# Four graph attention layers on one core: a layer's last four tiles in units of 2, 2 instead of 2, 1, 1

## The chip, the cores and the metric

The kernel runs on one core of a Trainium2 chip. The core has TensorE (PE in the trace, its weight loads PEld), VectorE (DVE), ScalarE (ACT), GpSimd (POOL) and SyncE (SP), each with an instruction stream of its own; they meet only at semaphores. The metric is device time in microseconds (us), where less is better. The kernel before was timed at a median of 2705.72 us over three runs (2704.97 to 2707.47).

## The reference, cut to what matters

Four graph attention layers run over 8192 nodes with 128 features and one random adjacency matrix, which is sparse and whose first nodes have by far the most neighbours. For each layer:

```python
h = relu(layernorm(x))                  # per node
H = h @ W                               # 8192 x 128
e = leaky_relu(s_src[:, None] + s_dst[None, :])   # s_*: H @ a, per node
e = where(adj > 0, e, -huge)
x = x + softmax(e, axis=1) @ H          # layers 0, 1
# layer 2: weights under 1e-4 dropped, scaled by the degree; x + elu(H + ...)
# layer 3: four heads of 32 features, each with its own softmax; x + elu(...)
```

A layer needs the table H of all nodes before the first neighbour of the first node can be read. So the end of one layer and the start of the next are a barrier.

## The kernel before, in words

**First stage (up to about 860 us).** The adjacency matrix is read once and turned into lists of edges. The 8192 nodes are 64 tiles of 128 rows. The edges of a tile lie in chunks of 128; tile 0 has 34 chunks, later ones fewer, and every tile from 46 on has 3, so a layer has 333 chunks. The change does not touch this stage.

**The four layers.** A layer is a run over units (`GROUPING`, L193). A unit is a group of neighbouring tiles that every engine handles in one go: tiles 0 to 7 alone, then pairs, then groups of four (12 chunks at the end), and last `[60, 61]`, `[62]`, `[63]` with 6, 3 and 3 chunks. That makes 28 units, numbered 0 to 27; below they are called U0 to U27. For one unit:

- GpSimd gathers the rows of the table that the unit's edges point to, one indirect DMA for each chunk (L995). It runs ahead as far as a ring of rows in SBUF has room, and starts a layer when all 16 parts of the table and its mean row are written (`s_table`).
- SyncE streams in the unit's two 0/1 matrices, `turned` and `owners` (L826, L829), two units ahead. Those of the next layer's hub, U0, with 34 chunks, are issued at the last unit but one, and wait there until the last unit is weighed. It also writes the finished parts of the next layer's table (L786; one for each four tiles, a quad) and in layer 3 the output (L834).
- VectorE spreads scores by slot (`by_place`, L1699 or L1707), finds the row maxima and their shift (`row_shift`, L1745 to L1760), forms the edge scores (L1771 to L1779) and, one unit later, multiplies the gathered rows by their weights (`weigh`, L1836). Two units later it divides by the sums (`combine_rows`, L1843 and L1856, L1859 or L1849). In layers 2 and 3 `elu_rows` follows (L1867, L1870).
- ScalarE widens `turned` to fp32 (L1383), takes exponentials (L1408, L1409), and does three passes of elu (L1398, L1399, L1401).
- TensorE does `place` (L1119, L1124), `spread` (L1136), in layer 2 `sum_weights` and `spread_least` (L1147, L1158), and `sum_rows` (L1177), the fp32 product of the widened matrix with the weighed rows. One fp32 matmul is two records in the trace. The sums are cut in three parts that stand between the other steps of the next unit.

**The nodes for the next layer.** When a quad's four tiles are combined, its rows go through layernorm (L592, L597, L605, L607, L615), a transpose (L625), a relu (L634), the product with W (L644), a copy to `hs` (L661), and a split of the scores in bf16 parts (L653, L678 to L696). The split of quad 14 is done one unit after its copy. Quad 15, which is tiles 60 to 63, is complete only after the last unit; its whole chain lies between the last unit and the next layer.

**Order.** Each engine's program is written out by hand as a loop over `NU + 2` steps per layer. In step u VectorE does: by_place(u), combine(u-2), weigh(u-1), row_shift(u), elu(u-2), layernorm statistics of a quad that ended with u-2, edge scores(u), normalising that quad, and the split of a quad that ended with u-3. TensorE does: place(u), sums(u-1) first part, spread(u), sums(u-1) second part, transposes of a quad, sums(u-1) third part, product of a quad. The order is strict on each engine, so a unit adds a full step on every engine.

## Time and profile before

| | |
|---|---|
| profiled execution, its own time | 2707.06 us |
| span of that execution | 2705.6 us |
| median of the three timed runs | 2705.72 us |
| mean granted TensorE clock | 0.757 |
| PE busy, DVE busy | 1413.3 us (52%), 1715.0 us (63%) |
| ACT busy, POOL busy | 989.1 us (37%), 1693.8 us (63%) |
| DMA | 498.37 MB, mean 184 GB/s |

The profile is one execution. Busy time counts an engine's instructions; idle is what is left, and the profile names what ended it. The chain of work that ended last is followed back from the end; what an engine does outside that chain costs nothing. The four layers end at about 1310, 1766, 2242 and 2705 us of the span; the end of a layer is a stretch (36.6, 42.5 and 56.1 us long ahead of layers 1, 2 and 3) in which GpSimd has issued all gathers of the layer and waits for the next table.

### The profile page before, as it was taken

To read this page: it belongs to the slowest core of one execution; us is meant where nothing else is said; L and a number is where in the kernel's file an instruction comes from. 1 tells how busy PE (TensorE), PEld (TensorE's weight loads), DVE (VectorE), ACT (ScalarE), POOL (GpSimd) and SP (SyncE) were. 2 spreads that over 40 slices of the span, in tenths; PEclk is the share of its full clock that TensorE was granted. 3 is DMA by queue.
4 is the path that set the end of the run, shared out by engine and by line. 5 is a ranking of instruction groups with operands and counts; after the bars stand their busy time and mean duration, and the time that the engine had idled before them with its cause. 6 is when DMAs were issued, how large, how long until landed. Compare 5 with 4: busy or idle time off the path is not lost.

```text
span 2705.6 us, 59822 instructions
## 1 busy us (share of the span) xinstructions
PE 1413.3 (52%) x23450; PEld 1301.3 (48%) x23450; DVE 1715.0 (63%) x5458; ACT 989.1 (37%) x2125; POOL 1693.8 (63%) x2145
## 2 busy tenths in 40 slices
PE   0266555444443355456345455626776865456445
PEld 0265544444442254456245445626776764355345
DVE  6978899999996244446234445715665774566456
ACT  5467788888884011122111112201222230112122
POOL 2176665545445777776477777467777726577774
PEclk9999999999999966667566666656555556767676
DMA  8679999999994344344344444334353423435343
GB/s 291 243 286 368 365 385 401 397 401 385 405 402 176 88 118 124 93 128 99 84 123 107 117 111 110 87 75 127 102 134 99 123 55 93 109 97 146 104 128 83
DMA packets 168848, 498.37 MB, mean 184 GB/s; under 512 B 32712, under 2 KB 103616, under 8 KB 151152
## 3 DMA queue, kind: packets, MB, share of 16 engines
q1 hardware_dynamic: 121360, 404.83, 40.8%
q0 software_dynamic: 47200, 89.64, 15.3%
q8 instruction: 187, 3.06, 0.5%
q14 instruction: 101, 0.83, 0.1%
HBM read 450.01 MB, written 44.34 MB: 183 GB/s over the span
## 4 chain that ended last, share of the span: by engine, by line
POOL 47%; issue 18%; DVE 12%; PE 9%; DMA 7%; ACT 6%; SPq 1%; DVEq 0%; ACTq 0%; POOLq 0%
POOL arena L995 43%; DVE arena L1601 6%; ACT arena L1305 4%; DMA owner_dram<-arena 4%; PE AG L1040 3%; DMA arena<-in_adj 2%; PE AG L1177 2%; PE PT L1040 2%; POOL arena L941 2%; POOL arena L961 1%; DVE arena L1836 1%; DMA arena<-table,columns 1%; PE HN L644 1%; DVE stats L592 0%; DVE arena L1575 0%
## 5 line engine op out<-in xcount | busy, mean ns | idle before, releaser
L995 POOL DMA_INDIRECT arena<-table,columns x1332 | 1256.8, 944 | 567.4 <-issue 411.1
L1601 DVE FIND_INDEX8 arena<-ones,arena 128x8 uint32<-128x136 bf16 (+15 forms) x592 | 635.5, 1080 | 0.0
L1177 PE MATMUL AG<-arena 128*128 128x129 f32 (+2 forms) x2664 | 554.4, 379 | 103.0 <-DVE arena L1836 102.1
L1177 PEld LDWEIGHTS AG<-arena 128*128 128x128 f32 x2664 | 495.9, 280 | 113.4 <-DVE arena L1836 113.0
L1305 ACT ACTIVATE arena<-arena 128x896 bf16<-128x896 int32 (+17 forms) x656 | 511.5, 862 | 51.6 <-DMA arena<-in_adj 40.0
L1119 PE MATMUL D<-slot_mask,ident_b 128*128 128x16 bf16 (+3 forms) x252 | 48.7, 193 | 495.4 <-issue 407.7
L1699 DVE TENSOR_TENSOR arena<-PT,arena 128x768 bf16<-128x768 f32 (+10 forms) x81 | 75.1, 927 | 355.5 <-DMA arena<-table,columns 355.5
L961 POOL TENSOR_SCALAR arena<-iota_row,arena 128x128 bf16<-128x128 f32 x333 | 194.3, 601 | 160.8 <-DMA owner_dram<-arena 156.3
L1119 PEld LDWEIGHTS D<-slot_mask,ident_b 128*128 128x128 bf16 x252 | 27.4, 109 | 509.7 <-issue 421.9
L1383 ACT ACTIVATE arena<-arena 128x1536 f32<-128x1536 bf16 (+6 forms) x120 | 166.1, 1387 | 244.9 <-PE AG L1177 244.9
L1040 PE MATMUL AG<-arena 128*128 128x3 bf16 x5960 | 171.2, 167 | 81.5 <-issue 47.4
L1040 PEld LDWEIGHTS AG<-arena 128*128 128x128 bf16 x5960 | 166.4, 105 | 93.5 <-issue 49.3
L941 POOL TENSOR_SCALAR arena<-arena,first 128x544 bf16<-128x544 f32 (+9 forms) x63 | 119.7, 1900 | 131.6 <-ACT first L1321 131.6
L1836 DVE TENSOR_TENSOR arena<-arena,PT 128x1536 f32<-128x1536 f32 (+7 forms) x112 | 194.0, 1733 | 1.0
L1707 DVE TENSOR_TENSOR arena<-PT,arena 128x1024 bf16<-128x1024 f32 (+10 forms) x81 | 90.9, 1177 | 119.3 <-DMA arena<-table,columns 119.3
L1408 ACT ACTIVATE PT<-arena 128x12 f32<-128x12 f32 (+14 forms) x84 | 16.2, 193 | 409.2 <-DVE arena L1779 408.1
L1124 PE MATMUL D<-arena 128*128 128x16 bf16 (+3 forms) x3588 | 151.4, 196 | 0.0
L605 ACT ACTIVATE logv<-mv,eps 128x4 f32<-128x4 f32 x64 | 19.1, 298 | 352.2 <-DVE mv L597 352.2
L1136 PEld LDWEIGHTS D<-hs,arena 128*128 128x128 bf16 x3996 | 119.7, 103 | 50.8 <-DVE hs L1760 42.0
L1124 PEld LDWEIGHTS D<-arena 128*128 128x128 bf16 x3588 | 141.6, 109 | 1.1
L1136 PE MATMUL D<-hs,arena 128*128 128x2 bf16 (+1 forms) x3996 | 123.6, 166 | 32.4 <-DVE hs L1760 32.0
L1724 DVE CUSTOM_DVE_ANT_0 arena<-D,arena 128x512 f32<-128x512 f32 (+1 forms) x63 | 41.3, 662 | 154.3 <-PE D L1110 147.0
(176 smaller groups left out, 2276.4 us busy)
## 6 DMA issues: line engine op xcount, KB each, us to landing
arena<-in_adj SPq DMA_DIRECT2D x128, 2048.0 KB, 11.1
arena<-table,columns POOLq DMA_INDIRECT x1332, 2.6
table<-hs SPq DMA_DIRECT2D x48, 270.0 KB
arena<-turned_dram SPq DMA_DIRECT2D x20, 512.0 KB
arena<-owner_dram SPq DMA_DIRECT2D x20, 512.0 KB
arena<-turned_dram SPq DMA_DIRECT2D x24, 384.0 KB
arena<-owner_dram SPq DMA_DIRECT2D x24, 384.0 KB
arena<-turned_dram SPq DMA_DIRECT2D x24, 320.0 KB
```

Source lines behind the costliest of these rows:

```text
L941: pool.tensor_scalar(onehot[:, piece.item % 2, 0:wide], slot_numbers[:, HUB_SHIFT - SHIFT:HUB_SHIFT - SHIFT + wide], first[:, piece.item:p ...
L961: op = pool.tensor_scalar(turned_st[:, b % 2, c * P:(c + 1) * P], iota_row[:, :], listed_of(PIECES[j])[:, blk.chunk - PIECES[j].at + c, 2: ...
L995: pool.indirect_dma_start(out=rows[0:n, c, :], out_offset=None, in_=tables[l], in_offset=bass.IndirectOffsetOnAxis(ap=columns[0:n, unit.ch ...
L1040: op = nc.tensor.matmul(region[:, c, :], mark[:, at:at + P], of[:, k, :], start=k == 0, stop=k == n - 1)
L1124: op = nc.tensor.matmul(into, turned_chunk(l, unit, c), keyed[:, at:at + nh * K], start=False, stop=c == last and j == 2)
L1136: op = nc.tensor.matmul(into[:, c * 2 * nh:(c + 1) * 2 * nh], owner_chunk(l, unit, c), hs_parts[:, t, at:at + 2 * nh], start=j == 0, stop= ...
L1177: op = nc.tensor.matmul(AG[:, 256 * (t % 4):256 * (t % 4) + wide], turned32[n % 2][:, (c - first) * P:(c - first + 1) * P], rows[:, c, 0:w ...
L1305: op = nc.scalar.activation(into[:, at:at + wide], held[:, lo:lo + wide], ACT.Sign)
L1383: nc.scalar.activation(turned32[n % 2][:, 0:len(cs) * P], turned[:, at:at + len(cs) * P], ACT.Copy)\
L1601: op = nc.vector.max_index(where[:, i % 2, r, :], ones[:, 0:8], flags[i % 2][:, places[r]:places[r] + bounds[r + 1] - bounds[r] + 8])
L1707: op = nc.vector.tensor_tensor(keyed[:, j * C * nh * K:(j + 1) * C * nh * K].rearrange("p (c h k) -> p c h k", h=nh, k=K), place.unsqueeze ...
L1836: nc.vector.tensor_tensor(by_head, by_head, weights, ALU.mult).then_inc(s_weighted, 1)
```

## The change

Only the list of units changes. Its last two entries, `[62]` and `[63]`, become one entry `[62, 63]`, so a layer has 27 units and 26 is the last; it is called U26' here. The 333 gathers per layer stay as they are, and so do their order, the ring places of their rows and the arithmetic.

```diff
-GROUPING = [[t] for t in range(8)] + [[t, t + 1] for t in range(8, 24, 2)] + [list(range(t, t + 4)) for t in range(24, 60, 4)] + [[60, 61], [62], [63]]
+GROUPING = [[t] for t in range(8)] + [[t, t + 1] for t in range(8, 24, 2)] + [list(range(t, t + 4)) for t in range(24, 60, 4)] + [[60, 61], [62, 63]]
 UNITS = [Unit(u, tiles) for u, tiles in enumerate(GROUPING)]
 NU = len(UNITS)
```

TensorE at the end of layer 0, before, from the transposes (L625) of quad 14 on (`z` is a quad's normalised rows, `AG` the sums, `D` a bank for scores; here a fp32 matmul is one row):

```order
L625 MATMUL ZT<-ident,z 128x128 x4
L1177 MATMUL AG<-arena 128x129 x2
L644 MATMUL HN<-wext,z_t 128x130 x2
L644 MATMUL ZT<-wext,z_t 128x130 x2
L1119 MATMUL D<-slot_mask,ident_b 128x16
L1124 MATMUL D<-arena 128x16 x9
L1136 MATMUL D<-hs,arena 128x2 x9
L1177 MATMUL AG<-arena 128x129 x6
L625 MATMUL ZT<-ident,z 128x128 x4
```

And the same place now:

```order
L625 MATMUL ZT<-ident,z 128x128 x4
L1177 MATMUL AG<-arena 128x129 x2
L644 MATMUL HN<-wext,z_t 128x130 x2
L644 MATMUL ZT<-wext,z_t 128x130 x2
L1177 MATMUL AG<-arena 128x129 x6
L625 MATMUL ZT<-ident,z 128x128 x4
```

Place and spread of the last tile (L1119, L1124, L1136) have moved one step up, into the step of tile 62. The six matmuls of the sums of tiles 62 and 63 were three and three, with that spread and a wait for VectorE between them; they are now one run. They stand right behind the product of quad 14.

VectorE at the end of layer 0, before, from the split of quad 14 on (L653 to L696, `node_rest` is what the split leaves):

```order
L653 TENSOR_TENSOR z_total<-z_total,z_sum 128x1
L687 CAST hs<-hs 128x4x2
L690 TENSOR_TENSOR node_rest<-hs 128x4x2
L693 CAST hs<-node_rest 128x4x2
L696 TENSOR_TENSOR hs<-node_rest,hs 128x4x2
L1843 RECIPROCAL arena<-AG 128x1
L1856 SCALAR_TENSOR_TENSOR xs<-AG,arena,xs 128x128
L1836 TENSOR_TENSOR arena<-arena,PT 128x3x128
L1843 RECIPROCAL arena<-AG 128x1
L1856 SCALAR_TENSOR_TENSOR xs<-AG,arena,xs 128x128
L592 BN_STATS stats<-xs 128x6 x4
```

And now:

```order
L1836 TENSOR_TENSOR arena<-arena,PT 128x6x128
L653 TENSOR_TENSOR z_total<-z_total,z_sum 128x1
L687 CAST hs<-hs 128x4x2
L690 TENSOR_TENSOR node_rest<-hs 128x4x2
L693 CAST hs<-node_rest 128x4x2
L696 TENSOR_TENSOR hs<-node_rest,hs 128x4x2
L1843 RECIPROCAL arena<-AG 128x2
L1856 SCALAR_TENSOR_TENSOR xs<-AG,arena,xs 128x128 x2
L592 BN_STATS stats<-xs 128x6 x4
```

Before, the last unit was weighed (L1836) behind the split of quad 14, with a combine ahead of it. Now both last tiles are weighed ahead of the split, and one combine of two tiles stands between the split and the statistics of quad 15.

The queue of SyncE at the end of layer 0, as a piece of the difference:

```order
-L826 DMA arena<-turned_dram 128x384
-L829 DMA arena<-owner_dram 128x384
-L786 DMA table<-hs 128x4x135
-L826 DMA arena<-turned_dram 128x384
-L829 DMA arena<-owner_dram 128x384
+L826 DMA arena<-turned_dram 128x768
+L829 DMA arena<-owner_dram 128x768
 L786 DMA table<-hs 128x4x135
 L826 DMA arena<-turned_dram 128x4352
 L829 DMA arena<-owner_dram 128x4352
-L786 DMA table<-hs 128x4x135 x3
+L786 DMA table<-hs 128x4x135 x4
```

One pair of loads is gone, and four instead of three parts of the table (quads 12 to 15) stand behind the two large loads for the next layer's hub, 34 chunks each. GpSimd's program is the same row for row.

## Rows read from the trace of the kernel before

**Rows 1.** Page, section 5, costliest group: busy, mean ns, idle before it.
```profile
L995 POOL DMA_INDIRECT arena<-table,columns x1332 | 1256.8, 944 | 567.4 <-issue 411.1
```

**Rows 2.** View of waits, GpSimd: waited us in total, times, longest.
```profile
POOL arena L995 <- DMA table<-hbar_row: 92.7, 2, 56.1
```

**Rows 3.** View of source line 995, all gathers: from DMA to landing.
```profile
DMA to landing us min/median/max: 2.4/2.6/6.4
```

**Rows 4.** Timeline, VectorE, end of layer 0: start, us, engine, line, operation, idle.
```profile
1284.79 0.94 DVE L1836 TENSOR_TENSOR arena<-arena,PT 128x768 f32<-128x768 f32 x1
1292.13 0.61 DVE L1856 SCALAR_TENSOR_TENSOR xs<-AG,arena,xs 128x128 f32<-128x128 f32 x2
1301.00 0.88 DVE L592 BATCH_NORM_STATS2 stats<-xs 128x6 f32<-128x128 f32 x4
```

**Rows 5.** Timeline, TensorE matmuls, end of layer 0.
```profile
1270.67 2.93 PE L1177 MATMUL AG<-arena 128*128 128x129 f32 x12
1279.65 1.58 PE L1177 MATMUL AG<-arena 128*128 128x129 f32 x12
1292.83 1.07 PE L644 MATMUL ZT<-wext,z_t 128*128 128x130 f32 x4
1298.72 1.66 PE L1177 MATMUL AG<-arena 128*128 128x129 f32 x6 [2.01 <-DVE arena L1836]
```

**Rows 6.** Timeline, ScalarE and then VectorE, end of layer 1.
```profile
1747.72 0.38 ACT L661 ACTIVATE hs<-ZT 128x260 f32<-128x260 f32 x1
...
1750.17 0.69 DVE L678 TENSOR_REDUCE row_sum<-hs 128x4 f32<-128x512 f32 x1
1752.27 0.17 DVE L696 TENSOR_TENSOR hs<-node_rest,hs 128x8 bf16<-128x8 f32 x1
1755.70 0.87 DVE L592 BATCH_NORM_STATS2 stats<-xs 128x6 f32<-128x128 f32 x4
```

**Rows 7.** Timeline, ScalarE and then VectorE, end of layer 2.
```profile
2221.02 0.39 ACT L661 ACTIVATE hs<-ZT 128x272 f32<-128x272 f32 x1
2221.71 0.42 ACT L1398 ACTIVATE arena<-arena 128x256 f32<-128x256 f32 x1
2222.32 0.41 ACT L1401 ACTIVATE arena<-arena 128x256 f32<-128x256 f32 x1
...
2223.23 0.42 DVE L1870 TENSOR_TENSOR xs<-xs,arena 128x256 f32<-128x256 f32 x1
2225.28 0.16 DVE L653 TENSOR_TENSOR z_total<-z_total,z_sum 128x1 f32<-128x1 f32 x1
2226.24 0.19 DVE L696 TENSOR_TENSOR hs<-node_rest,hs 128x32 bf16<-128x32 f32 x1
2232.12 0.87 DVE L592 BATCH_NORM_STATS2 stats<-xs 128x6 f32<-128x128 f32 x4
```

**Rows 8.** Timeline, TensorE and VectorE, then GpSimd, end of layer 3.
```profile
2688.72 2.55 PE L1177 MATMUL AG<-arena 128*128 128x132 f32 x10
...
2682.43 0.88 DVE L1707 TENSOR_TENSOR arena<-PT,arena 128x192 bf16<-128x192 f32 x3
2685.36 0.26 DVE L1843 RECIPROCAL arena<-AG 128x16 f32<-128x16 f32 x1 [2.05 <-PE AG L1177]
2700.09 0.29 DVE L1870 TENSOR_TENSOR xs<-xs,arena 128x128 f32<-128x128 f32 x1
...
2678.52 0.90 POOL L995 DMA_INDIRECT arena<-table,columns  x1 [0.30 <-issue]
```

**Rows 9.** Stretches, end of layer 0: us, busy by engine, clock, DMA share, GB/s.
```profile
1277.00:1282.00 5.00, 2.99 (x36) 2.61 (x36) 4.62 (x24) 1.48 (x5) 0.02 (x1) 1.00 0.17 50
1298.00:1303.00 5.00, 1.66 (x6) 1.36 (x6) 2.47 (x13) 0.50 (x2) 0.00 (x0) 0.50 0.65 221
...
1308.00:1310.00 2.00, 0.55 (x3) 0.25 (x2) 0.71 (x5) 1.78 (x3) 0.00 (x0) 0.50 0.24 49
```

**Rows 10.** Timeline, queue of SyncE, end of layer 0.
```profile
1299.57 10.80 SPq L786 DMA_DIRECT2D table<-hs  x3
```

## The prediction

> **What bounds the kernel now.** I began with the costliest groups of the page. GpSimd issues 1332 gathers of 944 ns with some 0.30 us between them [rows 1], 333 for each layer at about 1.25 us. That is 415 us of each layer, back to back, and the gathers are what a layer's middle is made of. The change leaves them alone. Next I read who made GpSimd wait. It sat 92.7 us in two waits for the mean row of the next table, the longest 56.1 us [rows 2]. Those waits are the ends of layers: no gather can start before the last part of the table is written, so every microsecond that the last steps of a layer last is a microsecond of the whole. Last I read the timelines of those ends, where each engine goes through the last units step by step. The time is decided there, at four places: the ends of layers 0, 1 and 2, and the end of the kernel.
>
> The fixed point of such an end is the start of the layernorm statistics of quad 15. From there to the first gather of the next layer the program is the same, row for row, as before. These starts are at 1301.00, 1755.70 and 2232.12 us [rows 4, 6, 7]; in layer 3 it is the end of the last elu, 2700.09 + 0.29 = 2700.38 us [rows 8]. For each end I work out when the same point comes now.
>
> **Layer 0.** Up to the product of quad 14 the two programs run alike, only that the last unit's small operations are two tiles wide. They hardly cost more: the extra place and spread of 9 matmuls on TensorE, each about a quarter of a microsecond, lie beside VectorE's weigh and row shift. I take 0 to 0.1 us here. The product ends at 1292.83 + 1.07 = 1293.90 [rows 5]. The combine of tiles 60 and 61 stands at 1292.13, 0.61 us for its two tiles, with its reciprocal ahead; the weigh of a six-chunk unit, 0.94 us, then ends at about 1293.6 [rows 4]. So TensorE can start the sums of U26' at 1293.9. They are 12 records. Such a run took 2.93 us at one point of this end and 1.58 us at another [rows 5]. The granted clock was 1.00 (2.4 GHz) around the short one and 0.50 (1.2 GHz) in the stretch where the last sums now stand [rows 9], so I take 2.93: they end at 1296.85. The split of quad 14 on VectorE goes on beside them and ends at about 1295.7, since its copy comes at once behind the product. The combine of two tiles costs some 0.2 us for the reciprocal and 0.61 [rows 4], so the statistics start at about 1297.7. Before it was 1301.00: **3.3 us** gained. What went is a place, row shift, spread and edge score of a single tile behind the product, and a separate wait for the last weigh and its 1.66 us of sums [rows 5].
>
> **Layer 1.** The end differs by three more operations in the split. The wider operations cost 0.2 us here, since nothing waits on TensorE at that point and they stand in VectorE's own chain; one by_place less returns it later, but not to this path. The copy of quad 14 ended at 1747.72 + 0.38 = 1748.10 [rows 6], now about 1748.3. The split took from 1750.17 to 1752.44 [rows 6], 2.27 us, and now starts at once: 1750.6. The sums, from the product's end at about 1747.5 on and 2.93 us long, end at about 1750.5, so both arrive together. With 0.85 for the combine the statistics start at 1751.45 instead of 1755.70: **4.25 us**.
>
> **Layer 2.** Here ScalarE is in the chain. Wider operations ahead of the copy of quad 14 cost more: a widening of 6 chunks instead of 3 (0.3 us on ScalarE, ahead of an elu that VectorE waits for), and nine more matmuls of spread_least ahead of the product (0.24 us). I take 0.6. The copy ends at 2221.41 + 0.6 = 2222.0 [rows 7]. Behind it the three elu passes of tiles 60 and 61 take 2221.71 to 2222.73, 1.02 us [rows 7]: 2223.05. Two elu operations of VectorE at 0.42 [rows 7] with their gaps: 2223.95. The split, 2225.28 to 2226.43 [rows 7], 1.15 us: 2225.1. The sums of U26' began behind the product and are over by 2224.0. Combine 0.61, three elu passes for two tiles 1.02, two operations 0.88: the statistics start at 2227.7 instead of 2232.12: **4.4 us**.
>
> **Layer 3.** No nodes follow, so the saved step is smaller. The sums of tiles 60 and 61 end at 2688.72 + 2.55 = 2691.27 [rows 8], plus 0.35 for the wider spread. Combine and weigh bring 0.65 and 0.9: 2693.15. Twelve records of 132 columns are an estimate from ten at 2.55: 3.05, so 2696.2. Combine 0.65, elu 1.02 and 0.88: 2698.8 instead of 2700.38, 1.6 us. The last output is two tiles instead of one, for which I take off 0.1: **1.5 us**.
>
> **The sum** is 3.3 + 4.25 + 4.4 + 1.5 = 13.4 us. Against the profiled execution's own time, 2707.06 us (span 2705.6), that is 2693.7 us. That execution lay 1.3 us above the median of the runs, 2705.72, so for the median I predict **2692.3 us**, 0.5% less.
>
> **Costs I set at nothing, and their cover.** The gathers of tile 63 must have landed before the by_place of U26', where before those of tile 62 sufficed. The tightest place is layer 3. The last gather ends at 2678.52 + 0.90 = 2679.42 [rows 8] and lands 2.6 us later by the median, at most 6.4 [rows 3]; by_place stood at 2682.43 [rows 8], so it just fits. It takes 0.6 us longer, but VectorE was idle for 2.05 us behind it, waiting for TensorE's sums [rows 8]. A landing at 6.4 us would cost about 2 us, once. In the other layers GpSimd is further ahead. In layer 0 its wait was 92.7 - 56.1 = 36.6 us [rows 2] and ended some 3.6 us behind the last part of the table at 1310, so its last gather ended at about 1277, while the weigh at 1284.79 [rows 4], with a combine of 1.3 us and by_place ahead of it, puts by_place at about 1283: 6 us later.
>
> SyncE is the other one. At the end of layer 0 it waits for the last weigh, issues the two large loads, and then three parts of the table [rows 10]. The traffic that this starts dies out at about 1308.5, when a stretch of two microseconds has fallen to 49 GB/s [rows 9], under 2 us ahead of the last part at 1310. So the burst lasts about 10 us from the weigh on. Now the weigh ends at 1293.6, some 5 us ahead of the old loads, which were issued right before 1299.57 [rows 10]; that is 5.1 us earlier, the last part only 3.3 earlier, and the burst holds one part more (128 x 4 x 135 fp32 numbers, 276 KB, which is an estimated 1.2 us at the 221 GB/s of the stretch with the large loads [rows 9]). It ends at 1304.6, the last part is issued at 1306.7: covered by 2 us. Should it spill over, it costs 0 to 2 us in layer 0, and less elsewhere, as the gap there widens. The bounds of this term are thus 0 and 3 us over all layers; I take 0.
>
> The Trainium skill says of these queues (DMA: Bandwidth & Descriptors, Queues, rings and completion order) that descriptors on each DMA engine's ring are consumed in order, with the completion behind all earlier writes. By that rule the last part could not pass the large loads, and the burst's length would count in full, which is how I treated it; no row here shows the order itself.
>
> **Rivals.**
>
> *The clock rises.* The last sums now follow the product without a gap, so TensorE is busy for longer in one piece. If the clock is granted at 1.00 there, the run of 12 costs 1.58 instead of 2.93 [rows 5]: 1.35 us more gained in layers 0, 1 and 3, in layer 2 nothing, as ScalarE and VectorE end later. In layer 1 the split ends at the same time, so only 0.1 comes through. Together some 3 us, 2689.5. For it speaks that the clock was 1.00 for a while earlier in this end [rows 9]; against it, that it was 0.50 behind that in spite of sums and product. The Trainium skill (TensorE: Matmul & The Clock Gate, Part 1) says that the half clock is the default and that activity of TensorE releases it; by that rule a denser TensorE moves toward this case.
>
> *Part is lost in transfers.* The burst of SyncE or a late landing takes 4 to 6 us of the gain over the four ends: 2697.5. For it: the cover in layer 0 is only 2 us and I know its end only roughly. Against: layers 1 and 2 have more.
>
> *The gain doesn't reach the next layer.* If the start of a layer waited for the two large loads rather than for the table, or the middle stretched to its old end, the time would stay at 2705. Against it: GpSimd's wait is put down to the table's last row [rows 2].
>
> *Slower: the last gather rules the end.* If GpSimd were still gathering when VectorE comes to the last units, tile 62 could no longer be worked on while tile 63 lands, and everything behind the last landing would be twice as wide: sums 2.93 instead of 1.66 [rows 5], weigh 0.94 and combine 0.61 instead of about half of each [rows 4], some 2.0 us for each layer. The time would be 2705.7 + 8 = 2713.7. It decides once the last landing comes after the by_place of the last unit. The slack is near 0 in layer 3 (2682.0 against 2682.43), with 2 us of cover behind it. In layer 0 it is 3 us by the median landing, and gone only by the longest one (1277 + 6.4 against 1283). For all four layers together this is remote.
>
> **How the numbers follow.** Forecast as summed 0.70, clock 0.09, part lost 0.13, no gain 0.05, slower 0.03. The range of 8 in 10 reaches from the clock's case to the partial loss, with 1 us for the scatter of the runs: 2688.5 to 2698.5. About 0.2% (5.4 us) is what a measurement of this kernel tells from no change. Faster by more than that: the first two and most of the third, and somewhat less for what I have overlooked, 0.88; within 0.2%: 0.09; slower: 0.03.
>
> **What would show it.** In the profile after, GpSimd's waits for the mean row should sum to about 85 us instead of 92.7, and that for the padding row be some 4 shorter; GpSimd's gathers keep their 944 ns. The last 12 records of L1177 in layer 0 should start directly behind the product. The last step of layer 2 should be bound by ScalarE's elu. If the ends of layers are shorter but the total is not, the gathers took longer or the loads were late. If by_place of U26' shows a wait for gathers in layers 0 to 2, my slack was wrong.

## The result, and the profile after

The changed kernel takes 2690.16 us (median of four runs, 2683.0 to 2692.72), where the kernel before takes 2705.34 on the same chip (2704.83 to 2707.47). The ratio is 0.9936, with a 95% interval of 0.9919 to 0.9954. The two medians are 15.2 us apart; the ratio corresponds to 17 us, its interval to 12 to 22. The prediction had 13.4 us, from 2705.72 down to 2692.3. It is faster, as forecast, and by more than was summed: 0.9936 of the kernel before is 2688.0 us, half a microsecond under the low end of the range, 2688.5 (of the median 2705.72 that the prediction started from it is 2688.4). The median on its own, 2690.16, lies inside the range.

The profiled execution of the changed kernel took 2692.72 us, with a span of 2691.0: 14.6 less than the span before. From its page come the span, the busy times, the costliest group (busy us, mean ns, idle us ahead) and the waits of GpSimd (us, count, longest):

```profile
span 2691.0 us, 59691 instructions
...
PE 1402.8 (52%) x23450; PEld 1295.1 (48%) x23450; DVE 1706.6 (63%) x5381; ACT 986.7 (37%) x2108; POOL 1696.6 (63%) x2145
...
L995 POOL DMA_INDIRECT arena<-table,columns x1332 | 1258.5, 945 | 553.5 <-issue 410.9
...
POOL arena L995 <- DMA table<-hbar_row: 83.7, 2, 49.4
...
POOL arena L995 <- DMA table<-pad_row: 38.1, 1, 38.1
```

The gathers are what they were [rows 1]: 1332 of them, 945 ns each. The waits of GpSimd at the ends of layers shrank: 83.7 us where [rows 2] had 92.7, the longest 49.4 instead of 56.1, and 38.1 for the padding row instead of the 42.5 that stood there before. Together that is 13.4 us. VectorE lost 8.4 us of work and TensorE 10.5, but neither matters by itself: both were idle for a third of the span and more.

**Where in the ends.** The places that the prediction spoke of, on TensorE (start us, us, engine, line, operation, count; one fp32 matmul is two rows of the count):

```profile
1298.12 1.07 PE L644 MATMUL ZT<-wext,z_t 128*128 128x130 f32 x4
1298.99 1.92 PE L1177 MATMUL AG<-arena 128*128 128x129 f32 x12
...
2217.87 1.53 PE L1177 MATMUL AG<-arena 128*128 128x128 f32 x12
...
2680.35 1.37 PE L1177 MATMUL AG<-arena 128*128 128x132 f32 x10
2683.38 1.62 PE L1177 MATMUL AG<-arena 128*128 128x132 f32 x12 [1.66 <-DVE arena L1836]
```

In layer 0 the twelve records of the last sums start directly behind the product of quad 14, as forecast. They take 1.92 us, not the 2.93 that I put in. In layer 3 the ten records that took 2.55 [rows 8] take 1.37, and the last twelve 1.62.

VectorE at the same ends (same columns; in brackets the idle time ahead of the row and who ended it):

```profile
1300.89 0.17 DVE L696 TENSOR_TENSOR hs<-node_rest,hs 128x8 bf16<-128x8 f32 x1
1300.98 0.16 DVE L1843 RECIPROCAL arena<-AG 128x2 f32<-128x2 f32 x1
...
1301.82 0.87 DVE L592 BATCH_NORM_STATS2 stats<-xs 128x6 f32<-128x128 f32 x4
...
1752.17 0.17 DVE L696 TENSOR_TENSOR hs<-node_rest,hs 128x8 bf16<-128x8 f32 x1
...
1753.10 0.87 DVE L592 BATCH_NORM_STATS2 stats<-xs 128x6 f32<-128x128 f32 x4
...
2219.79 0.42 DVE L1867 SCALAR_TENSOR_TENSOR arena<-arena 128x256 f32<-128x256 f32 x1 [2.28 <-ACT arena L1401]
...
2223.35 0.42 DVE L1867 SCALAR_TENSOR_TENSOR arena<-arena 128x256 f32<-128x256 f32 x1 [1.09 <-ACT arena L1401]
...
2224.27 0.87 DVE L592 BATCH_NORM_STATS2 stats<-xs 128x6 f32<-128x128 f32 x4
...
2681.80 0.20 DVE L1843 RECIPROCAL arena<-AG 128x8 f32<-128x8 f32 x1
...
2685.03 0.21 DVE L1843 RECIPROCAL arena<-AG 128x8 f32<-128x8 f32 x1 [0.59 <-PE AG L1177]
...
2687.25 0.42 DVE L1870 TENSOR_TENSOR xs<-xs,arena 128x256 f32<-128x256 f32 x1
```

In layer 0 the split of quad 14 and the last sums arrive at the combine together: the sums are over at 1298.99 + 1.92 = 1300.91, the split at 1301.06, and the reciprocal has no wait ahead of it. In layer 2 both waits of VectorE are for the third elu pass of ScalarE, as the prediction said. In layer 3 TensorE's last sums keep VectorE waiting only 0.59 us.

**One scale for the ends.** A position in the span is not comparable across executions. The first layer's first gather stood at 865.70 here and at 862.63 before, in a stage that the change does not touch, while in the runs below it stood as low as 857.9. So I measure each end against itself. The first point is the combine of tiles 56 to 59, one unit ahead of everything that changed. The last is the fixed point of the prediction (statistics of quad 15; in layer 3 the end of VectorE's last operation). Each figure is a mean over four profiled executions, those of the two kernels and of runs below that do the same work in these ends (e8, e9 and e11 with the kernel before, e1, e4 and e10 with the changed one):

| us from combine of tiles 56 to 59 to the fixed point | layer 0 | layer 1 | layer 2 | layer 3 | sum |
|---|---|---|---|---|---|
| kernel before | 17.48 | 18.91 | 26.34 | 14.74 | 77.47 |
| changed kernel | 13.26 | 14.21 | 21.73 | 10.99 | 60.19 |
| gained | 4.22 | 4.70 | 4.61 | 3.75 | 17.3 |
| summed in the prediction | 3.3 | 4.25 | 4.4 | 1.5 | 13.4 |

Single executions of one kernel differ by up to 0.8 us in one of these figures, and by 1.0 to 1.2 in the sum of four. The gain is thus in the four ends and in the mechanism that was named. Layers 1 and 2 came within half a microsecond, layer 0 is short by 0.9 and layer 3 by 2.2.

### The profile page after: what moved, and what is told of

It reads as the page before. It is cut to its first block, busy times and chain, and to the rows that moved or that the text cites. A ratio compares the mean times of both kernels' runs of the same rounds, so it can differ in the third digit from the quotient of the medians.

```text
span 2691.0 us, 59691 instructions
## 1 busy us (share of the span) xinstructions
PE 1402.8 (52%) x23450; PEld 1295.1 (48%) x23450; DVE 1706.6 (63%) x5381; ACT 986.7 (37%) x2108; POOL 1696.6 (63%) x2145
## 4 chain that ended last, share of the span: by engine, by line
POOL 45%; issue 18%; DVE 12%; PE 11%; DMA 8%; ACT 6%; SPq 1%; DVEq 0%; ACTq 0%; POOLq 0%
POOL arena L995 42%; DVE arena L1601 6%; ACT arena L1305 4%; DMA owner_dram<-arena 3%; DMA arena<-in_adj 3%; PE AG L1040 3%; PE AG L1177 3%; PE PT L1040 2%; POOL arena L941 2%; POOL arena L961 1%; DMA arena<-table,columns 1%; DVE arena L1836 1%; PE HN L644 1%; PE ZT L625 1%; PE ZT L644 1%
## 5 line engine op out<-in xcount | busy, mean ns | idle before, releaser
L1119 PE MATMUL D<-slot_mask,ident_b 128*128 128x16 bf16 (+3 forms) x252 | 48.1, 191 | 502.8 <-issue 415.7
L1699 DVE TENSOR_TENSOR arena<-PT,arena 128x768 bf16<-128x768 f32 (+7 forms) x78 | 74.6, 956 | 360.3 <-DMA arena<-table,columns 360.3
L1119 PEld LDWEIGHTS D<-slot_mask,ident_b 128*128 128x128 bf16 x252 | 26.9, 107 | 516.5 <-issue 429.5
L1383 ACT ACTIVATE arena<-arena 128x1536 f32<-128x1536 bf16 (+8 forms) x116 | 165.2, 1428 | 245.9 <-PE AG L1177 245.9
L1836 DVE TENSOR_TENSOR arena<-arena,PT 128x1536 f32<-128x1536 f32 (+9 forms) x108 | 193.4, 1791 | 1.2 <-DVE PT L1827 0.3
L1707 DVE TENSOR_TENSOR arena<-PT,arena 128x1024 bf16<-128x1024 f32 (+9 forms) x78 | 90.6, 1216 | 121.8 <-DMA arena<-table,columns 121.8
L1408 ACT ACTIVATE PT<-arena 128x12 f32<-128x12 f32 (+17 forms) x81 | 15.7, 194 | 399.7 <-DVE arena L1779 398.6
L1124 PE MATMUL D<-arena 128*128 128x16 bf16 (+3 forms) x3588 | 148.7, 195 | 0.0
L1136 PEld LDWEIGHTS D<-hs,arena 128*128 128x128 bf16 x3996 | 119.4, 103 | 44.7 <-DVE hs L1760 42.0
L1124 PEld LDWEIGHTS D<-arena 128*128 128x128 bf16 x3588 | 139.3, 108 | 0.7
L1136 PE MATMUL D<-hs,arena 128*128 128x2 bf16 (+1 forms) x3996 | 123.2, 166 | 26.8 <-DVE hs L1760 26.5
```

Source lines behind the costliest of these rows:

```text
L1124: op = nc.tensor.matmul(into, turned_chunk(l, unit, c), keyed[:, at:at + nh * K], start=False, stop=c == last and j == 2)
L1136: op = nc.tensor.matmul(into[:, c * 2 * nh:(c + 1) * 2 * nh], owner_chunk(l, unit, c), hs_parts[:, t, at:at + 2 * nh], start=j == 0, stop= ...
L1383: nc.scalar.activation(turned32[n % 2][:, 0:len(cs) * P], turned[:, at:at + len(cs) * P], ACT.Copy)\
L1707: op = nc.vector.tensor_tensor(keyed[:, j * C * nh * K:(j + 1) * C * nh * K].rearrange("p (c h k) -> p c h k", h=nh, k=K), place.unsqueeze ...
L1836: nc.vector.tensor_tensor(by_head, by_head, weights, ALU.mult).then_inc(s_weighted, 1)
```

## The experiments

Every ratio is against the kernel before, run on the same chip, with its 95% interval. "Before" and "changed" name the two kernels.

### e1: the changed kernel once more

No edit; five rounds, to have the size of the gain and the scatter of the ends.

> The changed kernel, unchanged, timed again in five rounds against the kernel before, and profiled a second time. Theory A (my sum: only the removed step counts, the rest is scatter): ratio near 0.9950, 13.4 us less, and in the profile the ends of the layers, from the start of the last gather to the first gather of the next layer (for layer 3 to the end of the span), are 2.3 to 4.5 us shorter in layers 0 to 2 and about 1.5 us in layer 3. Theory B (the granted clock helps beside the step): ratio 0.9935 to 0.9945, and again at least one end in which a run of 12 records of the last sums takes about 1.6 us instead of 2.9. Theory C (the first profile's 6.7 and 5.5 us in layers 2 and 3 are landings of gathers that happened to be late in the profile of before): the ends of layers 2 and 3 differ between the two profiles of the same kernel by 1 us or more with the same clock.

Measured: 2691.88 us against 2707.7, 0.9935 [0.9919, 0.9951]. The gain is the same within the interval, 0.65% or 17.6 us. That fits theory B, at the edge of its ratios, with the last sums of layer 3 at 1.62 us again. Theory C fails: from the start of the last gather to the fixed point the two profiles of the changed kernel have 37.2 and 36.9 us in layer 2 and 18.3 and 18.1 in layer 3. The profiled execution shows what the granted clock does and does not decide. The view is the clock by core, of the changed kernel first and of e1 second:

```profile
core 0: 2691.0 us, clock 0.767
```

```profile
core 0: 2689.1 us, clock 0.620
```

The same program ran with a mean clock of 0.620 and was no slower. Most of the difference stands in the first 860 us, 1.00 against 0.60 (behind them it is 0.66 against 0.63), yet TensorE was busy there for 401.6 and 399.9 us, and the first gather came at 865.70 and 863.26. A mean clock is no price. The last twelve records of layer 0 took 2.23 us in this execution, against 1.92 in the other.

### e2: the opposite step

Four single units at the end instead of two of two, 29 units in a layer.

```diff
-... + [[60, 61], [62, 63]]
+... + [[60], [61], [62], [63]]
```

> Last four tiles of a layer as four units of one tile, so 29 units: one step more than before, two more than in the changed kernel. Step theory (each step at a layer's end is a fixed chain over all engines, whatever its width): the four ends get longer than before by about what the change took off them between the combine of tiles 56 to 59 and the last VectorE work, 4.3 + 4.7 + 4.7 + 4.0 = 17.7 us, less a little as a step one tile wide is cheaper than two: ratio to before 1.005 to 1.007, about 2722 us. Rival (the gain came from the higher clock or from luck in landings, not from the step): within 5 us of before.

Measured: 2719.94 us against 2705.39, 1.0055 [1.0037, 1.0072]; that is 14.5 us slower than before. From the combine of tiles 56 to 59 on, the ends take 21.5, 22.8, 32.1 and 18.8 us, 17.6 us more than before in sum (4.0, 3.8, 5.8 and 4.0). Adding one step costs about what removing one gives. So what is bought and sold is the step itself, 4 to 6 us of it for each layer, whichever tiles it holds.

### e3: one unit of four

```diff
-... + [[60, 61], [62, 63]]
+... + [[60, 61, 62, 63]]
```

> Last four tiles as one unit of four, so 26 units: one step less than in the changed kernel. Step theory alone: about 16 us less, and some 8 us back for twice the width of the last sums, weigh and combine: about 2682 us. Rival (the last gather rules the end, the slower case of my prediction): by_place of the last unit must wait until the gathers of all four tiles have landed, which is 3.5 us behind the start of the last gather, while it would stand at about -3 us by VectorE's order; then the ends keep most of their length, about 2694 us, no faster than the changed kernel, and the profile shows VectorE waiting for gathers (L1699, L1707) for several us at each end.

Measured: 2686.17 us, 0.9931 [0.991, 0.9952], which is not to be told from the changed kernel's 0.9935. It lies between the two times that were expected, 2682 by the step alone and 2694 by the rival; as the rival had it, it is no faster than the changed kernel. The next step removed brings nothing that can be measured, and layer 3 shows why. VectorE there, and TensorE below it (columns as above):

```profile
2657.73 2.69 DVE L1707 TENSOR_TENSOR arena<-PT,arena 128x768 bf16<-128x768 f32 x3 [5.93 <-DMA arena<-table,columns]
...
2669.37 0.26 DVE L1843 RECIPROCAL arena<-AG 128x16 f32<-128x16 f32 x1 [2.77 <-PE AG L1177]
...
2676.74 0.26 DVE L1843 RECIPROCAL arena<-AG 128x16 f32<-128x16 f32 x1 [3.24 <-PE AG L1177]
...
2679.46 0.69 DVE L1867 SCALAR_TENSOR_TENSOR arena<-arena 128x512 f32<-128x512 f32 x1 [1.73 <-ACT arena L1401]
```

```profile
2672.07 4.64 PE L1177 MATMUL AG<-arena 128*128 128x132 f32 x24 [2.74 <-DVE arena L1836]
```

The `by_place` of the unit of four waits 5.93 us for the last of its gathers, while the tiles 60 and 61 that have landed cannot be worked on. Then 24 records of sums stand alone behind the weigh (4.64 us), and VectorE waits 3.24 us for them. This is the slower rival of the prediction, one unit size further on. The whole end of layer 3, from the start of the last gather to the end of the span, takes 29.3 us against 21.2 to 21.9 in the changed kernel. In layers 0, 1 and 2 the unit's `by_place` waits for gathers too, 5.6, 3.9 and 0.8 us, so that the combine of tiles 56 to 59 stands 14.0 and 13.7 us behind the start of the last gather in layers 0 and 1, where the changed kernel has it at 9.7 and 10.1. (In the changed kernel the unit that waits so is the one of tiles 56 to 59, ahead of the last gather; the last two wait for none.) But behind that combine the unit of four is shorter, and the whole ends come out 0.2, 1.6 and 2.8 us shorter than in the changed kernel by the mean of its four profiles. With the 7.7 us lost in layer 3 the four ends are 3.1 us longer; the middles of this profile were 3.3 us shorter than those of the changed kernel, and why they were is not known. A list of units that differs by layer, four tiles in layers 0 to 2 and two and two in layer 3, would leave the loss out and keep the 4.6 us of the other three, which is an estimate from these ends; it was not tried.

### e6 and e7: the same count of units, cut unevenly

```diff
-... + [[60, 61], [62, 63]]
+... + [[60], [61, 62, 63]]          (e6)
+... + [[60, 61, 62], [63]]          (e7)
```

> Last four tiles as units of one and three, 27 units as in the changed kernel; only the width of the last two differs. Step theory: the number of steps decides, the last unit's width costs 1 to 2 us for each layer (18 records of sums instead of 12, weigh and combine half as long again): 2694 to 2699 us, still faster than before. From the last VectorE work to the end of the span the changed kernel has 3.3 us and the kernel before 5.2. If that hangs on how wide the last output is, it is 3.5 us here (three tiles); if it hangs on the length of the program, it can be anything.

> Last four tiles as units of three and one, 27 units. Step theory: the last unit is cheaper than in the changed kernel by 1 to 2 us for each layer (6 records of sums instead of 12), the one ahead of it dearer by about as much, since it waits for the gathers of three tiles: 2688 to 2694 us. If the width of the last output decides the last 5.2 or 3.3 us, it is 5.2 us here, one tile as before.

Measured: e6 2693.97 us, 0.9956 [0.994, 0.9972]; e7 2690.2 us, 0.9947 [0.9927, 0.9966]. Both have 27 units and both are faster than before. Two and two is ahead of each by the middle of the intervals, and no more than that: the intervals overlap. The ends from the combine of tiles 56 to 59 on:

| us | layer 0 | layer 1 | layer 2 | layer 3 |
|---|---|---|---|---|
| changed, [60, 61], [62, 63] | 13.3 | 14.2 | 21.7 | 11.0 |
| e6, [60], [61, 62, 63] | 14.1 | 15.3 | 22.3 | 14.5 |
| e7, [60, 61, 62], [63] | 11.7 | 14.6 | 21.9 | 12.4 |

What the last unit holds stands alone at the end, so three tiles there are dear, most of all in layer 3, where no nodes follow and the sums of 18 records, a wider combine and the elu come one after another. With one tile last, the end from that combine on is 1.6 us shorter in layer 0 and 0.2 to 1.4 longer in the others, and the combine itself comes 3 us later in layer 3, since the `by_place` of the unit of three waits 2.7 us for its gathers. The count of units decides most (14.5 us for one more, 17 for one less), their cut 3 to 6 by these ratios.

### e4: table parts ahead of the hub's loads

The prediction saw a burst on SyncE, with only 2 us of cover. Here SyncE writes the table parts of quads 12 and 13 ahead of the two large loads of the next hub, and no longer behind them.

```diff
-                        if unit.u < NU - 1 and g + 2 < LAYERS * NU:
+                        ahead = unit.u == NU - 2 and l < 3
+                        if not ahead and unit.u < NU - 1 and g + 2 < LAYERS * NU:
...
+                        if ahead:
+                            if unit.u - 3 in QUAD_DONE:
+                                save_table(l + 1, QUAD_DONE[unit.u - 3])
+                            if unit.u - 2 in QUAD_DONE:
+                                save_table(l + 1, QUAD_DONE[unit.u - 2])
+                            stream_owners(g + 2)
+                            continue
+                        if l < 3 and unit.u == NU - 1 and NU - 4 in QUAD_DONE:
+                            continue
```

> The changed kernel, but SyncE writes the table parts of quads 12 and 13 ahead of the two large loads for the next layer's hub instead of behind them (the parts of quads 14 and 15 stay behind). Theory A (the burst of loads is covered): the same time as the changed kernel within 1 us. Rival (the burst spills over the last part of the table in at least one layer): 1 to 3 us faster, and the wait from the last part's issue to the first gather, 3.6 to 4.0 us in the changed kernel, gets shorter.

Measured: 2691.62 us, 0.9929 [0.9912, 0.9946], beside 0.9935 for e1. SyncE's queue at the end of layer 0, of the changed kernel and then of e4 (start us, time until the last of the group, queue, line, what is written, count):

```profile
1298.97 0.32 SPq L826 DMA_DIRECT2D arena<-turned_dram  x1
1299.33 0.43 SPq L829 DMA_DIRECT2D arena<-owner_dram  x1
1299.81 11.39 SPq L786 DMA_DIRECT2D table<-hs  x4
1311.24 0.40 SPq L792 DMA_DIRECT2D table<-hbar_row  x1
```

```profile
1286.05 9.68 SPq L786 DMA_DIRECT2D table<-hs  x2
1298.18 0.33 SPq L826 DMA_DIRECT2D arena<-turned_dram  x1
1298.55 0.43 SPq L829 DMA_DIRECT2D arena<-owner_dram  x1
1300.18 9.67 SPq L786 DMA_DIRECT2D table<-hs  x2
```

Two of the four parts were out before the large loads, and the time did not change by anything that can be measured. From the fixed point to the first gather of the next layer e4 took 12.3, 14.4 and 13.3 us, the three other profiles of the changed kernel 13.1, 14.4 and 13.3 by the mean, the kernel before 12.9, 14.4 and 13.7. The 0.9 us in layer 0 stand in a single profile, and half of them ahead of the issue of the mean row. From the issue of the last part to the first gather it is 3.7 us in e4 and 4.0 to 4.2 in the three others, where the kernel before has 3.6 to 4.0. So in these kernels the burst is covered, and the term at nothing was right to within some tenths of a microsecond. This also speaks against the second rival, in which part of the gain went into transfers.

The cover in layer 0 is thin, though, as the next experiment shows.

### e5: TensorE kept busy, in both kernels

The rival of the clock says that TensorE gets its high clock because the last sums now stand behind the product without a gap. If the clock alone made the gain, one could have it without the change: let TensorE do idle matmuls in the gaps. The filler writes into a bank of scores that is no longer read; it comes ahead of each spread from unit 24 on (10 matmuls), ahead of the transposes of quads 12 to 14 (8 each) and of quad 15 (30), and ahead of the last sums (10). The same edit went into both kernels.

```diff
+            def keep_warm(g, n):
+                for _ in range(n):
+                    nc.tensor.matmul(D[(g + 1) % 2][:, 0:P], ident_b[:, :], ident_b[:, :], start=True, stop=True)
...
+                if unit.u >= 24:
+                    keep_warm(l * NU + unit.u, WARM_SPREAD)
...
+                        if u == NU:
+                            keep_warm(l * NU + NU - 1, WARM_SUMS)
...
+                        if quad is not None and u >= 24:
+                            keep_warm(l * NU + min(u, NU - 1), WARM_NODES if u < NU else WARM_LAST)
```

> The kernel before, with idle TensorE filled by matmuls that compute nothing of use (128 x 128 x 128 bf16 into a score bank that is no longer read): 10 ahead of each spread from unit 24 on, 8 ahead of the transposes of quad 14, 10 ahead of the last unit's sums, 30 ahead of the transposes of quad 15. Nothing of the computation is left out. Theory B (the clock in the ends is worth time): the granted clock in the ends goes from 0.50 to 1.00 and the kernel is 4 to 10 us faster than before, since sums, product and transposes of the end take 0.6 of their time. Theory A (the clock is a side matter): within 2 us of before, or up to 4 us slower where the filling delays TensorE.

> The changed kernel with the same filling at the same places. With the clock at 1.00 in the ends of both kernels, what is left between this one and the filled kernel before is the removed step alone. Theory A: 11 to 14 us between the two filled kernels (a little less than the 13.4 of the sum, as a removed step is cheaper at the high clock). Theory B: the same 11 to 14 us here, but the unfilled pair differs by 15 to 17 us because the changed kernel has the high clock for more of its ends; so the filling gains less on the changed kernel than on the kernel before, by 2 us or more.

Measured: before with filler 2706.47 us, 0.9989 [0.9975, 1.0003]; changed with filler 2689.36 us, 0.9926 [0.9907, 0.9946]. Their quotient is 0.9937, 17 us, as good as the pair without. Both theories had expected 11 to 14 us here, which is too little. In layer 0 the filler did what it was meant to. The view is the end of layer 0 in one window (busy us and count of PE, PEld, DVE, ACT, POOL, then the granted clock, DMA share and GB/s), first of the kernel before in the profile of e8, below, then of the kernel before with filler:

```profile
1285.00:1304.00 19.00, 11.77 (x91) 10.14 (x89) 13.01 (x66) 4.64 (x16) 0.00 (x0) 0.67 0.15 42
```

```profile
1285.00:1304.00 19.00, 13.63 (x174) 12.20 (x172) 14.55 (x77) 4.76 (x17) 0.00 (x0) 1.00 0.17 49
```

The clock went from 0.67 to 1.00 over the whole end of layer 0. In the other ends it rose less. From the combine of tiles 56 to 59 to the fixed point the kernel before with filler had 1.00, 0.78, 0.72 and 0.88 (e8, without: 0.65, 0.67, 0.57 and 0.81), and the changed kernel with filler 1.00, 0.76, 0.83 and 1.00 (the first profile, without: 0.74, 0.76, 0.72 and 1.00).

In the kernel before, the ends from the combine on got shorter, 15.3, 18.3, 25.9 and 14.2 us where they had been 17.5, 18.9, 26.3 and 14.7. That is 3.8 us. But ahead of that combine the four ends lost 4.2, of which 3.4 in layer 0, where it stands 12.0 us behind the start of the last gather instead of 8.6. Whether that is the filler's own time or chance is not known, and the filler did not pay. With filler in both, the changed kernel is still ahead by 15.7 us in the ends (3.4, 4.0, 5.1 and 3.2), against 17.3 without it. Layer 0 is the one end in which both filled kernels ran at 1.00 throughout; there 3.4 of 4.2 us remain. So most of the gain, nine tenths by this pair, is the step. What the clock adds is some 1.6 us by the ends. This rests on one profile of each filled kernel, where sums of ends differ by 1.0 to 1.2 us among equal kernels, and the times of the whole kernels don't show it.

The filled kernels also show how thin the cover of SyncE's burst is. In layer 0 their last table part is issued 7.6 us behind the fixed point, 1.4 sooner than without filler, and the first gather follows it after 5.5 us (before) and 5.7 (changed) instead of 3.6 to 4.2. The view is the microsecond ahead of that issue (columns as above), of the changed kernel and then of the changed kernel with filler:

```profile
1309.84:1310.84 1.00, 0.00 (x0) 0.00 (x0) 0.69 (x5) 1.00 (x1) 0.00 (x0) 0.50 0.18 24
```

```profile
1300.23:1301.23 1.00, 0.00 (x0) 0.00 (x0) 0.69 (x5) 1.00 (x1) 0.00 (x0) 1.00 1.25 171
```

Without filler the burst had died down to 24 GB/s when the last part was issued; with it, it still ran at 171. That the burst is what held up the last part is the likely reading, but no run parts the two: e4's order was not tried with the filler.

### e8: the kernel before once more, one profile

> The kernel before, profiled a second time, to see what of its layer ends repeats. Clock theory (in the end of layer 3 the kernel before always runs at the low clock, and the changed one at the high one): the sums of tiles 60 and 61 there again take about 2.5 us for 10 records and the last ones 1.7 us for 6, and from the combine of tiles 56 to 59 to the last VectorE work it is 15.0 us within 0.5. Scatter theory: these are 1 us or more shorter this time. And from the last VectorE work to the end of the span it is again 5.2 us, if that belongs to the program and not to the run.

Measured: 2709.77 us, beside a median of 2709.14 for the kernel before. The clock theory had expected the low clock in layer 3 again, 2.5 us for the ten records and 15.0 us for the end from the combine on; they took 1.37 and 14.4. This profile tells apart what the clock and what the step did in layer 3. TensorE and VectorE there:

```profile
2691.99 1.37 PE L1177 MATMUL AG<-arena 128*128 128x132 f32 x10
```

```profile
2693.62 0.88 DVE L1707 TENSOR_TENSOR arena<-PT,arena 128x192 bf16<-128x192 f32 x3
2694.42 0.20 DVE L1843 RECIPROCAL arena<-AG 128x8 f32<-128x8 f32 x1
```

The ten records took 1.37 us at the high clock, and were over at 2693.36. The reciprocal behind them still came at 2694.42, with no wait ahead of it: VectorE was busy with the `by_place` of tile 63 (0.88 us for its three operations). The combine of tiles 60 and 61 stood 5.78 us behind that of 56 to 59 in this profile, 5.95 in the first one at the low clock, and 5.11 in the changed kernel. The profiles of e9 and e11 repeat it: 1.37 us and 5.8. So the low clock at this place was that of one profile in four of the kernel before. A cheaper run of sums was worth almost nothing here as long as the dropped unit's `by_place` stood in the way. That block is part of the step, and I had left it out of the sum.

### e9, e10, e11: the last two microseconds

From the end of VectorE's last operation to the end of the span the kernel before takes 5.22 us, the changed one 3.33. All that is left in this stretch is the last output's DMA and the end of each program. The views are one window of each, before and changed (columns as in e5):

```profile
2700.38:2705.60 5.22, 0.00 (x0) 0.00 (x0) 0.01 (x1) 0.00 (x0) 0.00 (x0) 0.50 0.08 22
```

```profile
2687.67:2691.00 3.33, 0.00 (x0) 0.00 (x0) 0.01 (x1) 0.00 (x0) 0.00 (x0) 0.69 0.19 52
```

It is not a matter of one execution. Every profile of a program with 28 units shows 5.1 to 5.3 us there (five of them), every other 2.9 to 3.5 (nine, with 26, 27 and 29 units). Nor is it the width of the output: e2 and e7, whose last output is one tile as before, take 2.9 and 3.3. What could differ is where a program ends, so each was given a few instructions more that do nothing.

```diff
+                for _ in range(14):
+                    sp.nop()         (e9 in before, e10 in changed: SyncE, ahead of its last wait)
...
-                pe.nop()
+                for _ in range(17):
+                    pe.nop()         (e11 in before: the same on ACT, DVE and POOL)
```

> The kernel before with 14 empty instructions more on SyncE, ahead of its last wait for the output, while that wait would be idle anyway. All kernels with 28 units so far show 5.2 us from the last VectorE work to the end of the span, and those with 26, 27 or 29 units 2.9 to 3.5, whatever the width of their last output. If that hangs on where in its instruction stream SyncE ends, this kernel shows about 3.3 us and is 2 us faster than before (ratio about 0.9993); if it hangs on another engine or on the loads in the queue, 5.2 us again.

> The changed kernel with 14 empty instructions more on SyncE ahead of its last wait, which makes up for about those that its SyncE has fewer. If the place where SyncE's stream ends is the cause of the last 2 us, this kernel shows 5.2 us behind the last VectorE work and is 2 us slower than the changed kernel (ratio 0.9942); otherwise 3.3 us as the changed kernel and the same ratio, 0.9935.

> The kernel before with 16 empty instructions more at the end of the programs of TensorE, ScalarE, VectorE and GpSimd, none on SyncE. If the last 2 us hang on where one of these four streams ends, the stretch behind the last VectorE work falls from 5.2 to about 3.3 us; if on SyncE's, it stays.

Measured: e9 1.0003 [0.9993, 1.0012], e10 0.9928 [0.9911, 0.9944], e11 0.9996 [0.9986, 1.0007], with 5.1, 3.4 and 5.1 us behind VectorE's last operation. The lengths of the programs' ends don't move it.

The traces do tell which engine is late. Each closes its program with a semaphore instruction (L269). The view is that source line in the last microseconds, TensorE's closing instruction (as PEld) and VectorE's, with their starts, of the kernel before and of the changed one:

```profile
L269 PEldq EVENT_SEMAPHORE  x1: 51/51/51, 2703.4 to 2703.4; - x1
L269 DVEq EVENT_SEMAPHORE  x1: 21/21/21, 2705.6 to 2705.6; - x1
```

```profile
L269 PEldq EVENT_SEMAPHORE  x1: 51/51/51, 2690.9 to 2690.9; - x1
L269 DVEq EVENT_SEMAPHORE  x1: 21/21/21, 2690.9 to 2690.9; - x1
```

In all five profiles with 28 units VectorE's comes 1.6 to 2.2 us behind the last of the other four; in the nine others it comes with them. So with 28 units it is not the last output that the end waits for, but the end of VectorE's own program, and the 16 instructions more that e11 put there did not move it. Why it is late stays open. These 1.9 us are a part of the gain that the change gets with 27 units, and that a program of 26 or 29 gets too, so they have nothing to do with the step.

## Where the prediction was right, and the step that failed

The mechanism was right and the size was too small: 13.4 us were summed, and about 17 came. What failed is the price of the runs of sums: the prediction took them at the low clock, 2.93 us for the twelve records of layer 0 and 3.05 for those of layer 3, where 2.1 by the mean and 1.62 were measured. With a `by_place` of 0.88 us that was left out of the sum, it made the gain of layer 3 too small by 2.2 us and that of layer 0 by 0.9. Another 1.9 us came from behind the last operation of VectorE, where no term stood.

**What bounds the kernel: right.** The gathers kept their 945 ns, the middle of each layer (first to last gather) its 413 to 435 us, and the gain is in the ends. Adding up the means: the ends from the combine of tiles 56 to 59 on give 17.3 us and the tail 1.9. Ahead of that combine the changed kernels lose 0.7 (9.7, 10.1, 16.0 and 7.3 us behind the start of the last gather instead of 8.6, 9.4, 17.1 and 7.3). Behind the fixed point they gain 0.4. Their middles are 2.1 us longer in sum, most of it in layers 2 and 3, where single profiles of one kernel differ by up to 1.9 and 3.1 us, so this is not to be told from chance. With the middles the balance is 16.8 us, a ratio of 0.9938, and without them 18.9 us, 0.9930. Measured were 0.9936 and 0.9935.

**The step that failed: the price of the last sums.** For layer 0 I took 2.93 us for the twelve records of the last sums, because the stretch where they now stand had shown a clock of 0.50 [rows 9]. The clock of that stretch belonged to the program before, where the last six records took 1.66 us in all four profiles. In four profiles of the changed programs the twelve took 1.92, 2.23, 1.61 and 2.65 us in layer 0, 2.19, 2.62, 2.56 and 1.61 in layer 1, 1.50 to 1.59 in layer 2 and 1.62 in layer 3. So in layer 0 the term was 0.8 us too dear by the mean, and that is nearly all of the difference between 3.3 and 4.2. The view by windows shows the clock, of the changed kernel (the last sums of layer 0 and of layer 3) and of the kernel before (the same place in layer 0; and the sums of tiles 60 and 61 in layer 3):

```profile
1298.00:1302.00 4.00, 2.91 (x18) 2.67 (x17) 2.52 (x11) 0.67 (x2) 0.00 (x0) 0.78 0.50 144
2683.00:2686.00 3.00, 1.62 (x12) 1.42 (x12) 1.81 (x5) 0.79 (x3) 0.00 (x0) 1.00 0.19 51
```

```profile
1298.00:1302.00 4.00, 1.66 (x6) 1.36 (x6) 2.08 (x9) 0.00 (x0) 0.00 (x0) 0.50 0.55 168
2688.00:2691.00 3.00, 2.60 (x20) 2.51 (x19) 2.79 (x11) 0.35 (x3) 0.00 (x0) 0.50 0.10 29
```

The clock rival, to which I gave 0.09 and 3 us, described this: it came true in part, as an addition to the forecast rather than in its place. e5 puts it at some 1.6 us. It was weighed as an event that comes or doesn't, where the clock in fact changes its level several times within an end, and differs from one execution to the next at the same instruction.

**Layer 3: the same price twice, and a block left out.** Summed were 1.5 us, measured 3.75 and another 1.9 behind. The twelve last records, estimated at 3.05 from ten at 2.55, took 1.62, so that the way from the combine of tiles 60 and 61 to the last one is 3.23 us instead of 4.55. The ten records at 2.55 were the reading of one profile at the low clock; e8 shows the same ten of the same program at 1.37, as the changed kernel has them. And the 0.88 us of the dropped `by_place` ahead of the combine of tiles 60 and 61 were not in the sum. Together these two made the way between the first two combines 5.11 us instead of the 6.3 that I had put in (5.95 and 0.35); by e8, cheaper sums alone, with that block still in place, bring 0.2. The tail is none of the terms; I took off 0.1 there, and measured were 1.9 us gained, whose cause is open.

**Layers 1 and 2: right, by their steps.** Layer 1 got 4.70 us instead of 4.25. There the split of quad 14 comes last: it is over at 1752.17 + 0.17 = 1752.34 in the profile, the sums 1.1 us earlier, and so their shorter run brought little. The prediction had both at the same time. Layer 2 got 4.61 instead of 4.4, and both waits are for ScalarE's elu. That the two sums come out this close is partly luck, as single profiles of one kernel differ by 0.3 to 0.6 us in these ends.

**The costs set at nothing: right, with less cover than was summed.** The burst on SyncE is covered (e4), but in layer 0 it ends about 1 us ahead of the last part, where the prediction had 2, and behind a last part issued 1.4 us sooner the first gather came some 1.5 us late (e5). The gathers are covered too: `by_place` of the last unit waits for none in the changed kernel. The limit is near, though: with a unit of four, the wait is there in every layer (e3).

**The other rivals.** "Slower: the last gather rules the end" did not happen at two tiles, and its mechanism was seen at four. "The gain doesn't reach the next layer" fell with GpSimd's waits. Of the loss in transfers nothing was found. What the prediction had announced of those waits, about 85 us and some 4 less for the padding row, came out as 83.7 and 4.4 less.

**The range.** It ended at the clock's case, 2689.5, less one microsecond. Both ends of the unknown clock were at hand in [rows 5], 1.58 and 2.93 us for a run of twelve, and in layer 3, where I knew only the low one, the bound from below was missing: at the high clock the ten and the twelve records together would have cost 2.6 us less. The rival had counted 1.35 of that, for the twelve alone; the 1.3 us left would have moved the low end to 2687.2.

## What to carry to other kernels

Where a pipeline of small dependent steps drains into a barrier, count the steps behind the last input and not the work: one more or one less was worth 14.5 to 17.6 us here, 4 to 6 us a layer, while the cut of the same tiles moved 3 to 6, with intervals that overlap. Here merging paid as long as the merged unit did not wait for its last input; the unit of four waited up to 5.9 us for it, and brought nothing more. A duration of TensorE that was read at one clock gets both ends as bounds at every place where the program around it changes, and a second profile of the kernel before would have shown both in layer 3.

## What was not expected of the hardware

- The same twelve records at the same place took 1.61 to 2.65 us in four profiles of programs that are alike there. The mean granted clock over a run was 0.620 to 0.625 in three profiles of the changed program (e1, e4, e10) and 0.767 in a fourth, without a difference in time that could be measured.
- Raising the clock of the ends by filler (to 1.00 in layer 0, to 0.72 to 0.88 in the others) brought 3.8 us from the last common combine on, and the kernel as a whole 0.9989 [0.9975, 1.0003].
- Between the last operation of VectorE and the end of the span lie 5.1 to 5.3 us with 28 units and 2.9 to 3.5 with 26, 27 and 29, and it is VectorE's closing instruction alone that is late. Neither the width of the last output nor 14 to 16 instructions more at the programs' ends changed it. Why is open.
